# DLRM interaction tower: Gram by sample in four column groups, eleven tables by one-hot matmul, new order of work

## What was changed

Eleven tables are hot (1000 or 1250 rows each), of which the first chunk uses seven; a table of 1250 rows is made in three pieces (4, 3, 3 blocks) in place of two. Gathers go in batches of four tables through a ring of four row buffers. X is a ring of three tiles, and ps_hot has two banks. The Gram takes one matmul for each sample (26 by 26), whose output goes to one of four groups of 32 partitions, all in one PSUM bank; there are two steps of 64 samples in a tile. A tile's turns come in its own period, its Gram at the period's end, and the MLP runs half a chunk later. The Gram is stored by one DMA a tile; raw tables and weights land where their low parts will be.

```diff
-HOT_ROWS = ((3, 1000), (8, 1000), (10, 1000), (12, 1000), (14, 1000), (15, 1000), (21, 1000), (1, 1250))
+HOT_ROWS = ((3, 1000), (8, 1000), (10, 1000), (12, 1000), (14, 1000), (15, 1000), (21, 1000),
+            (1, 1250), (4, 1250), (9, 1250), (13, 1250))
-PIECE = KMAX // 2
+PARTS = {8: ((0, 4), (4, 8)), 10: ((0, 4), (4, 7), (7, 10))}
+PIECE = 4
+HOT = (7,) + (NH,) * (CHUNKS - 1)
-SLOTS = 8
+NQ = 32
+GSTEPS = 2
+GG = GT // GSTEPS
+XS = 3
+RS = 4
+def period_pieces(T):
+    c, t = divmod(T, TILES)
+    mine = [p for p in PIECES if p[0] == c]
+    after = [p for p in PIECES if p[0] == c + 1]
+    if t == 1:
+        return after[:len(after) // 2]
+    return mine if c == 0 else mine[len(mine) // 2:]
+SLOTS = 13
-XT_AT = {2: (0,), 4: (1,), 6: (2,), 7: tuple(range(3, TB))}
-Z_STEP, DENSE_STEP = 2, 3
-MLP_EVEN = {4: ("h1", 0), 5: ("h1", 1), 6: ("h1", 2), 7: ("h1", 3)}
-MLP_ODD = {4: ("h2", 0), 5: ("h2", 1), 7: ("y", 0)}
+Z_SLOT, DENSE_Z_SLOT, DENSE_SLOT = 9, 8, 10
+MLP_ODD = {0: ("h1", 0), 2: ("h1", 1), 4: ("h1", 2), 6: ("h1", 3)}
+MLP_EVEN = {1: ("h2", 0), 4: ("h2", 1), 7: ("y", 0)}
...
+def xt_at(T):
+    n, out = len(batches(T)), {}
+    for b in range(n):
+        out.setdefault((b + 1) * slots(T) // n - 1, []).append(b)
+    return out
...
-        rows = sb("rows", [P, NC, D])
-        X = sb("X", [P, 2, CHUNK * NV])
-        G = sb("G", [P, GM, GT])
+        rows = sb("rows", [P, RS, GB, D])
+        X = sb("X", [P, XS, P, NV])
+        G = sb("G", [P, NM, NQ])
...
-                for j in range(J):
-                    sp.dma_start(z_dram[T % 2, j, :, :, :],
-                                 G[j * NV:j * NV + NM, j * NM:(j + 1) * NM, :]).then_inc(g_stored, 16)
+                sp.dma_start(z_dram[T % 2, :, :, :, :].rearrange("j n m g -> (j n) (m g)"),
+                             G[:, :, :].rearrange("p m g -> p (m g)")).then_inc(g_stored, 16)
...
-            def gram(T, b):
-                k = STEPS * T + b
-                if b == 0:
-                    pe.wait_ge(hot_in_x, NH * (T // TILES + 1))
+            def gram(T, h):
+                if h == 0:
+                    pe.wait_ge(hot_in_x, TABLE_NO[T // TILES, HOT[T // TILES] - 1] + 1)
                     pe.wait_ge(dense_in_x, T + 1)
-                    pe.wait_ge(xt_in_x, TB * (T + 1))
-                if k >= 2:
-                    pe.wait_ge(gram_in_g, k - 1)
+                    pe.wait_ge(xt_in_x, BATCH_NO[T, len(batches(T)) - 1] + 1)
+                    if T == 0:
+                        pe.wait_ge(g_zero, 1)
+                if GSTEPS * T + h > 0:
+                    pe.wait_ge(gram_in_g, GSTEPS * T + h)
                 for i in range(GG):
-                    s0 = (GG * b + i) * J
-                    four = x_tile(T)[:, s0:s0 + J, :]
-                    last = nc.tensor.matmul(ps_g[0:GP, b % 2, i * GM:(i + 1) * GM],
-                                            four.rearrange("p j n -> p (j n)")[:, 0:GP], four[:, :, 1:NV],
-                                            start=True, stop=True)
+                    for j in range(J):
+                        one = x_tile(T)[:, NQ * j + GG * h + i, :]
+                        last = nc.tensor.matmul(ps_g[NQ * j:NQ * j + NM, i * NM:(i + 1) * NM], one[:, 0:NM],
+                                                one[:, 1:NV], start=True, stop=True)
                 last.then_inc(gram_done, 1)
...
             for T in range(NTILE):
-                for s in range(SLOTS):
-                    if c + 1 < CHUNKS:
-                        hot_piece(c + 1, *divmod(SLOTS * t + s, 2))
-                    if 2 * s < STEPS:
-                        gram(T, 2 * s)
-                        gram(T, 2 * s + 1)
-                    if T + 1 < NTILE:
-                        for b in XT_AT.get(s, ()):
-                            turn(T + 1, b)
+                for s in range(slots(T)):
+                    if s < len(pieces):
+                        hot_piece(*pieces[s])
+                    for b in xt_at(T).get(s, ()):
+                        turn(T, b)
                     if mlp_at(T, s):
-                        mlp_item(c - 1, *mlp_at(T, s))
+                        mlp_item(*mlp_at(T, s))
+                gram(T, 0)
+                gram(T, 1)
...
-            def gram_evac(T, b):
-                act.wait_ge(gram_done, STEPS * T + b + 1)
+            def gram_evac(T, h):
+                act.wait_ge(gram_done, GSTEPS * T + h + 1)
...
-                nc.scalar.copy(G[0:GP, :, GG * b:GG * (b + 1)],
-                               ps_g[0:GP, b % 2, 0:GG * GM].rearrange("p (i q) -> p q i", i=GG)
-                               ).then_inc(gram_in_g, 1)
+                nc.scalar.copy(G[:, :, GG * h:GG * (h + 1)],
+                               ps_g[:, 0:GG * NM].rearrange("p (i m) -> p m i", i=GG)).then_inc(gram_in_g, 1)
```

More of the change, by code:

```diff
@@ L16 @@
 NM = NV - 1
-HOT_ROWS = ((3, 1000), (8, 1000), (10, 1000), (12, 1000), (14, 1000), (15, 1000), (21, 1000), (1, 1250))
-HOT = tuple(t for t, _ in HOT_ROWS)
-COLD = tuple(t for t in range(NT) if t not in HOT)
-NH, NC = len(HOT), len(COLD)
+HOT_ROWS = ((3, 1000), (8, 1000), (10, 1000), (12, 1000), (14, 1000), (15, 1000), (21, 1000),
+            (1, 1250), (4, 1250), (9, 1250), (13, 1250))
+RANK = tuple(t for t, _ in HOT_ROWS) + tuple(t for t in range(NT) if t not in dict(HOT_ROWS))
+NH = len(HOT_ROWS)
 KP = 125
@@ L50, with slots, batches, gathered_until @@
 NPAIR = NV * (NV - 1) // 2
+PIECES = tuple((c, q, part) for c in range(CHUNKS) for q in range(HOT[c]) for part in range(len(PARTS[KT[q]])))
+PIECE_NO = {p: n for n, p in enumerate(PIECES)}
+TABLE_NO = {p: n for n, p in enumerate((c, q) for c in range(CHUNKS) for q in range(HOT[c]))}
+def period_pieces(T):
[6 more added lines that the diff above has]
+SLOTS = 13
+def slots(T):
+    return max(SLOTS, len(period_pieces(T)))
+def batches(T):
+    cold = range(HOT[T // TILES], NT)
+    return [cold[i:i + GB] for i in range(0, len(cold), GB)]
+BATCH_NO = {x: n for n, x in enumerate((T, b) for T in range(NTILE) for b in range(len(batches(T))))}
+def gathered_until(T, b):
+    k = BATCH_NO[T, b]
+    return 16 * sum(len(batches(TT)[bb]) for (TT, bb), n in BATCH_NO.items() if n <= k and n % RS == k % RS)
 Z_N = ((0, 1, 2, 3, 4, 18), (5, 6, 7, 8, 9, 10, 11, 24), (12, 13, 14, 15, 16, 17, 19, 20, 21, 22, 23, 25))
@@ L120, in dlrm_kernel @@
         w1_hi = sb("w1_hi", [P, ZK + 1, H1], F32R)
+        with nc.sbuf_tensor("w1_raw", [P, ZK + 1, H1], F32) as w1_raw:
+            pass
         w1_lo = sb("w1_lo", [P, ZK + 1, H1], F32R)
         w2_hi = sb("w2_hi", [P, M1, H2], F32R)
+        with nc.sbuf_tensor("w2_raw", [P, M1, H2], F32) as w2_raw:
+            pass
         w2_lo = sb("w2_lo", [P, M1, H2], F32R)
-        w_stage = sb("w_stage", [P, H1])
         w3_sb = sb("w3_sb", [P, M2])
@@ L165, in dlrm_kernel @@
         z_ones = sem("z_ones")
+        g_zero = sem("g_zero")
         iota_ready = sem("iota_ready")
@@ L250, in load_table @@
             def load_table(q):
[L251 to L256, removed]
+                src = hot_tables[q].rearrange("(p k) d -> p (k d)", k=KT[q])
+                for p0, p1 in ((0, 112), (112, KP)):
+                    sp.dma_start(table(tab_raw, q)[p0:p1, :], src[p0:p1, :]).then_inc(hot_loaded[q], 16)
@@ L274, in _ @@
             load_table(1)
-            load_ids(0, 2)
+            sp.dma_start(idx_sb[:, 1:NTILE, :], idx[:, 1:NTILE, :]).then_inc(idx_loaded[1], 16)
+            load_dense(0)
+            load_ids(2)
             load_table(2)
[L277 to L285, removed]
@@ L286, in _ @@
-            load_w(sp, 0)
+            load_ids(3)
+            for q in range(3, NH):
+                load_table(q)
+            for item in range(W_ITEMS):
+                load_w(item)
             sp.dma_start(w3_sb[:, :], w3.rearrange("(k p) o -> p (k o)", p=P), allow_slow_non_contiguous=True
@@ L290, in _ @@
                          ).then_inc(small_loaded, 16)
-            load_dense(1)
-            for q in range(IDS):
-                load_ids(1, q)
             sp.wait_ge(z_ones, 1)
+            n = IDS
             for T in range(NTILE):
                 c, t = divmod(T, TILES)
[L299 to L307, removed]
+                last = TABLE_NO[period_pieces(T)[-1][:2]] if period_pieces(T) else len(tables) - 1
+                upto = min(last + IDS, len(tables))
+                mine = list(range(n, upto))
+                n = max(n, upto)
+                for i in range(max(len(mine), len(Z_AT) if T > 0 else 0)):
+                    if T > 0 and i < len(Z_AT):
+                        if i == 0:
+                            store_g(T - 1)
+                        load_z(T - 1, i)
+                    if i % 4 == 3 or i >= len(Z_AT) or T == 0:
+                        if mine:
+                            load_ids(mine.pop(0))
+                for m in mine:
+                    load_ids(m)
+                if t == 1 and c + 1 < CHUNKS:
+                    load_dense(c + 1)
```

(175 more changed lines are left out.)

221 lines of the change are left out of this document (99 added, 122 removed).

## The program it belongs to

```python
# 2048 samples; 26 tables of 128 columns: 1 of 125000 rows, 8 of 12500, 10 of 1250, 7 of 1000
e = jnp.stack([tbl_0[ids[:, 0]], ..., tbl_25[ids[:, 25]]], axis=1)        # [2048, 26, 128]
all_vecs = jnp.concatenate([dense_proj[:, None, :], e], axis=1)           # [2048, 27, 128]
interactions = jnp.einsum('bnd,bmd->bnm', all_vecs, all_vecs)             # Gram of each sample
rows, cols = np.triu_indices(27, k=1)
z = jnp.concatenate([dense_proj, interactions[:, rows, cols]], axis=1)
h = jnp.concatenate([z, r_dense_proj], axis=1)                            # [2048, 607]
h = jnp.maximum(h @ W_top1 + b_top1, 0.0)                                 # 512
h = jnp.maximum(h @ W_top2 + b_top2, 0.0)                                 # 256
y = h @ W_top3                                                            # [2048, 1]
```

## Where the time went without the edit

| | |
|---|---|
| time, median of 3 runs | 436.15 us (433.4 to 436.25) |
| profiled execution | 437.6 us, its span 435.4 us |
| mean granted TensorE clock | 0.926 |
| PE busy | 356.6 us (82%), 2977 matmuls |
| GpSimd busy | 278.4 us (64%) |
| VectorE, ScalarE busy | 207.8 us (48%), 199.6 us (46%) |
| mean DMA rate | 99 GB/s |

### One profiled run, no edit

How to read it: one execution, slowest core, us unless ns; L and a number is a source line. 1 busy time by engine, 2 the same in 40 slices (tenths; PEclk the granted TensorE clock), 3 DMA queues, 4 the chain that set the end, 5 groups by cost and what they waited for, 6 DMA issues and landing times.

```text
span 435.4 us, 7778 instructions
## 1 busy us (share of the span) xinstructions
PE 356.6 (82%) x2977; PEld 349.6 (80%) x2977; DVE 207.8 (48%) x235; ACT 199.6 (46%) x384; POOL 278.4 (64%) x296
## 2 busy tenths in 40 slices
PE   0357379959789998999999999989999998949346
PEld 0346379858789998999999999989999897849346
DVE  2447465728164736473648273837474644010202
ACT  1133226644525662566456635664555455524201
POOL 6757601777777777777777777777777777760000
PEclk9868859998989998999999999999999999897759
DMA  3545612664443435454544444445545433240100
GB/s 99 175 146 162 188 65 67 159 111 119 75 138 71 131 65 147 68 138 68 147 77 125 73 146 74 128 75 139 86 120 91 112 83 92 60 100 4 45 4 2
DMA packets 50195, 43.27 MB, mean 99 GB/s; under 512 B 32568, under 2 KB 42248, under 8 KB 50160
## 3 DMA queue, kind: packets, MB, share of 16 engines
q0 software_dynamic: 9216, 18.89, 20.8%
q1 hardware_dynamic: 39968, 22.58, 19.0%
q10 hardware_dynamic: 976, 1.31, 1.1%
HBM read 37.20 MB, written 5.55 MB: 98 GB/s over the span
## 4 chain that ended last, share of the span: by engine, by line
PE 32%; POOL 28%; issue 15%; DMA 13%; SPq 8%; DVE 3%; ACT 1%; POOLq 0%; DVEq 0%
POOL rows L328 28%; PE ps_hot L344 12%; PE ps_g L370 7%; SPq L266 7%; DMA X<-tbl 4%; PE ps_m L376 3%; PE ps_m L378 3%; PE ps_m L377 3%; DMA z_dram<-G 3%; DMA rows<-tbl,idx_sb 3%; PE ps_xt L356 3%; DVE onehot L564 2%; DMA ids_b<-ids_rows 2%; DMA z_raw<-z_dram 1%; SPq L262 1%
## 5 line engine op out<-in xcount | busy, mean ns | idle before, releaser
L328 POOL DMA_INDIRECT rows<-tbl,idx_sb x288 | 277.5, 964 | 111.8 <-issue 85.6
L564 DVE TENSOR_TENSOR onehot<-ids_b,ps_row 125x1024 fp32r<-125x1024 int32 (+1 forms) x128 | 159.7, 1253 | 107.8 <-DMA ids_b<-ids_rows 67.3
L344 PE MATMUL ps_hot<-onehot,tab_hi 125*128 125x256 f32 x528 | 96.7, 310 | 52.5 <-DVE onehot L564 15.1
L344 PEld LDWEIGHTS ps_hot<-onehot,tab_hi 125*128 125x128 f32 x528 | 76.7, 203 | 56.6 <-issue 38.2
L370 PE MATMUL ps_g<-X 128*107 128x104 f32 x1024 | 109.1, 262 | 0.4 <-ACT X L463 0.4
L370 PEld LDWEIGHTS ps_g<-X 128*107 128x107 f32 x1024 | 105.6, 178 | 0.5 <-issue 0.5
L470 ACT COPY G<-ps_g 107x416 f32<-107x416 f32 x128 | 64.6, 507 | 55.1 <-PE ps_g L370 50.1
L344 PE MATMUL ps_hot<-onehot,tab_lo 125*128 125x256 f32 x528 | 89.4, 296 | 0.0
L344 PEld LDWEIGHTS ps_hot<-onehot,tab_lo 125*128 125x128 f32 x528 | 77.6, 204 | 0.3 <-DVE tab_lo L615 0.3
L463 ACT COPY X<-ps_xt 128x512 f32<-128x512 f32 (+1 forms) x80 | 50.3, 650 | 49.8 <-PE ps_xt L356 49.8
L457 ACT COPY X<-ps_hot 128x256 f32<-128x256 f32 x64 | 43.3, 677 | 28.5 <-PE ps_hot L344 26.0
(11 more groups left out here) (39 smaller groups left out, 171.2 us busy)
## 6 DMA issues: line engine op xcount, KB each, us to landing
ids_b<-ids_rows SPq DMA_DIRECT2D x64, 125.0 KB
z_dram<-G SPq DMA_DIRECT2D x64, 84.5 KB
rows<-tbl,idx_sb POOLq DMA_INDIRECT x288
X<-tbl SPq DMA_DIRECT2D x7, 500.0 KB
dense_x<-dense_t SPq DMA_DIRECT2D x8, 128.0 KB, 8.0
X<-tbl SPq DMA_DIRECT2D x1, 625.0 KB
h<-w_pairs ACTq DMA_DIRECT2D x2, 256.0 KB, 4.7
w_stage<-w_dense SPq DMA_DIRECT2D x1, 256.0 KB, 7.4
```

The lines of the kernel that those rows point to most:

```text
L328: pool.indirect_dma_start(rows[:, q, :], None, cold_tables[q], bass.IndirectOffsetOnAxis(ap=idx_sb[:, T, q:q + 1], axis=0)).then_inc(gathe ...
L344: last = nc.tensor.matmul(acc, w[0:KP, K0[q] + part * (KT[q] // 2) + i, :], onehot[0:KP, part, i, :], start=(part == 0 and i == 0 and w is ...
L564: nc.vector.tensor_tensor(onehot[0:KP, part, 0:n, :], ids_b[0:KP, k % IDS:k % IDS + 1, :].broadcast_to([KP, n, CHUNK]), ps_row[0:KP, row0: ...
```

## Expected

TensorE was to replace GpSimd as the bound at 24.4 us a tile: first two tiles done near 56 us, thirteen full tiles ending at 373, last tile 14, tail 32, about 419 us. Expected 422 us, range 392 to 468.

## Timing with the edit

Run time went up by 24.0%.

| | before | after |
|---|---|---|
| time, median | 435.77 us | 539.03 us |
| ratio, 95% interval | | 1.240 (1.232 to 1.247) |
| profiled execution, its span | 437.6, 435.4 us | 542.6, 539.9 us |
| mean granted TensorE clock | 0.926 | 0.834 |
| end of the Gram of tile 1 | 95.8 us | 97.3 us |

The end of a Gram is taken as the start of its last copy out of PSUM, in ScalarE's timeline. 14 x (29.44 - 21.97) = 104.6 us, which is the whole difference of the spans (104.5 us). So start and tail cost what they did before the change, and the loss is one of period, the time from the end of one tile's Gram to the end of the next.

A forecast was written before the change was run, and what follows sets the result against it.

The forecast's parts named there:

- the sum of a tile's period: Steady tile on TensorE: 18.0 us before the Gram, 4.1 us Gram, about 2.3 us new waits, together 24.4 us.
- The waits that the sum had: Last turn's copy before the Gram and one PSUM bank between its two halves: about 2.3 us a tile.
- full clock: TensorE's matmul spacings: taken from a run busy 23.4 of 24 us at full clock; no clock loss was added.
- the forecast of 419 us: Whole kernel: full tiles end at 373 us, last tile takes 14, tail 32; the stated expectation was 422 us.
- the last tile: End of the run: the last tile, without one-hot pieces, takes 14 us.
- A Gram matmul would take 16 ns where 26 to 30 was feared.: TensorE's Gram, 256 small matmuls: 16 ns each with partial overlap of the column groups, 4.1 us a tile.
- the feared case: Gram matmuls without overlap, 26 to 30 ns: period 27 to 28 us, 460 to 473 us; slower overall 0.36.
- GpSimd would stop being the bound.: GpSimd's gathers: 15 a tile make 18.7 us, against 18 making 22.4 us, so it stops being the bound.
- TensorE's 22.1 us of work a tile: TensorE, steady tile: one-hot 11.5, turns 2.2, MLP 4.3, so 18.0 us, plus a Gram of 4.1 us.
- A period is then 24.4 us, no shorter than before: Steady tile: period of 24.4 us, set against a period before the change read as about 24.4 us.
- The first two tiles done near 56 us, held by 38 gathers.: Start of the run: the first two tiles, held by 38 gathers, are done with their Gram near 56 us.
- VectorE just under the period.: VectorE's one-hot build: rises from 10 to 15 us a tile and stays just under the period.

## Afterwards

### Why the prediction was wrong

**Main cause.** The three more hot tables put more one-hot work on TensorE and VectorE than the saved gathers were worth, and the new order makes both engines wait for the transfers of z (the Gram on its way through DRAM to the MLP) and of the next dense block. With the new Gram and the new order, but eight tables, z read only after the next Gram and the dense block loaded first, the kernel took 431.8 us, 4.0 us under the kernel before. Three more hot tables add 59.3 us to that, and the two waits put back add 48.0 us: 107.3 - 4.0 = 103.3 us, the measured loss. The two parts are not independent: with the waits in place the tables cost 90.4 us, and with eight tables the waits cost 16.9 us. Two readings fit this, and no run tells them apart: the eleven tables' pieces and id loads stand before and behind the same wait, and the 18 gathers of the kernels with eight tables (22.4 us a tile) leave little to gain below their periods of 23.9 and 22.8 us.

How the 59.3 us arise: with the waits removed, eleven tables had a period of 25.9 us and eight one of 22.8 us, which makes 43.7 us over 14 tiles; the other 16 us are at the start (tile 1's Gram ends at 94.4 against 78.3 us). The period of 22.8 us is that of 18 gathers. With 15 gathers TensorE takes over: over 13 tiles it was busy 290.7 of 344.1 us, and of its idle time only 15.2 us were waits for one-hots, while 33.5 us lay before and inside the Gram. Busy time by stretches, a chunk of the kernel before, then the 13 full tiles (from the end of tile 1's Gram to the end of tile 14's) of the kernel after, and of the one with z read after the Gram and the dense block first (PE, PEld, DVE, ACT, POOL, granted clock):

```profile
180.00:223.70 43.70, 43.08 (x394) 42.91 (x393) 24.79 (x29) 24.53 (x49) 33.34 (x35) 1.00 0.48 105
```
```profile
97.30:488.70 391.40, 309.83 (x5220) 289.61 (x5220) 212.41 (x240) 123.48 (x229) 185.73 (x195) 0.85 0.33 79
```
```profile
94.40:438.50 344.10, 290.69 (x5219) 270.58 (x5219) 212.60 (x241) 123.31 (x228) 184.62 (x195) 0.97 0.37 90
```

The second and third do the same work. The 47.3 us between them are 19.1 us of slower matmuls (309.83 - 290.69, clock 0.85 against 0.97) and 28.2 us less idle time. So two fifths of what the waits cost came through the clock.

**The step that failed** is the sum of a tile's period: 22.1 us of TensorE's work and 2.3 us of waits, 24.4 us. Over the 13 full tiles the period was 30.1 us, 74 us more than forecast in all. TensorE's waits in the same 391.4 us of the kernel after (total, times, longest):

```profile
PE ps_hot L408 <- DVE onehot L622: 42.0, 43, 4.0
PE ps_g L434 <- ACT X L525: 16.8, 13, 3.0
PE ps_g L434 <- issue: 11.6, 13, 1.8
PE ps_g L434 <- ACT G L532: 9.6, 13, 0.9
```

- The waits that the sum had, before and inside the Gram, came to 38.0 us where it had 13 x 2.3 = 29.9: 8 us more. That is nearly right.
- It had no wait for one-hots. They were 42 us, 3.2 us a tile, and 15.2 us once z was read after the Gram and the dense block came first. Behind the longest of them VectorE itself waits for z: the prediction counted the engines' work and never followed the Gram's result through SyncE's single queue back to the engines that read it.
- It took full clock for granted. The clock was 0.85, and TensorE's work took 309.8 us where the sum had 13 x 22.1 = 287.3: 22.5 us more.

Of the 121 us by which the forecast of 419 us missed the profiled span, these are 74. Another 41 are the start (below), 7 the last tile (20.8 us for 14), and the tail was 2 us shorter than forecast.

Point by point:

- *A Gram matmul would take 16 ns where 26 to 30 was feared.* On the safe side: 128 of them in 2.01 us, the last itself 0.22 us long, make 14 ns each at the lower clock, and 127 in 1.25 us (the last 0.18) make 8.5 ns at the full one. With the old form in the new order the kernel took 575.1 us, 36 more. So the time went past the 460 to 473 us of the feared case, and by another way than that case: the small matmuls came at 8.5 to 14 ns, not at 26 to 30.
- *GpSimd would stop being the bound.* Right: it waited 160 us for TensorE. But room on GpSimd is worth nothing once TensorE sets the period.
- *TensorE's 22.1 us of work a tile (18.0 and a Gram of 4.1).* Right near full clock: 290.7 / 13 = 22.4 us at 0.97. In the kernel as changed it was 23.8 us. The Gram's share of 4.1 us was too high (3.3 us in the kernel at 0.97) and the rest a little too low.
- *"A period is then 24.4 us, no shorter than before".* The kernel before had 21.97 us, near its 18 gathers of 1.245 us each. 24.4 us was already 2.4 us worse a tile; the baseline was misread, and with the right one the same sum forecasts a loss in every period.
- *The first two tiles done near 56 us, held by 38 gathers.* Most of the gain that was forecast lay here. Measured 97.3 us. The start is held by TensorE, VectorE and the queue: the ids of the fifth table are loaded only after all tables and weights, and VectorE waits 21 us for them. The kernel before took 95.8 us to the same point, so this made the forecast too fast and the change no slower.
- *VectorE just under the period.* True of its busy time (212.4 / 13 = 16.3 us a tile), but with two one-hot buffers it can work only two pieces ahead, and it stood mostly 6 to 9 us in each Gram. Cutting its build to about a quarter gave 17 us by the median.

### What to carry to other kernels

Work moved from an engine at its limit to another pays only by the room that the other has: 18 gathers took 22.4 us, as long as the whole period of 22.0 us, but TensorE was busy 43.1 of 43.7 us of a chunk too. The three tables brought it 30 matmuls of 0.12 us a tile, 3.6 us, and the new Gram saved 3.1 us a tile (109.1 - 59.4 us in 16 tiles), so the one ate up the other. Follow each transfer through its queue as a chain of its own, from the producer to the first in-order engine that reads the result: a loop of store, 22 loads and a read in mid-period took 27 us of a tile, and no engine's busy time showed it. Read a result as late in an engine's order as its user allows, and when cutting either of two engines that wait for each other changes little, look for the third chain.

### What the runs showed of the hardware

- Small matmuls whose outputs go to four groups of 32 partitions in turn came every 8.5 ns at full clock (26 weight columns by 26 moving columns, two matmuls for each fp32 product) and every 14 ns at the lower one. TensorE's timeline in the kernel with the Gram between the next tile's one-hot pieces:

```profile
285.32 1.25 PE L434 MATMUL ps_g<-X 128*26 128x26 f32 x127
```

The Trainium skill, "TensorE: Matmul & The Clock Gate", Back-to-back issue gap, gives about 25 ns as the least distance of two matmuls of 1 to 64 columns. With outputs in four groups this trace does not agree: 8.5 ns is 2.9 times as fast. The Trainium skill, "TensorEngine Tiling (Array Packing)", Theoretical Speedup, says that four tiles with a dimension of 32 or less give up to four times, and the trace fits that. No run put the small outputs into one group, so that it is the groups that do it is not isolated.

- The clock fell to its lower level after two waits of about 1 us each, with one piece between them, and stayed there through a Gram in which TensorE was busy 3.89 of 5.70 us (337.4 to 343.1 us). It rose again 4.2 us after dense one-hot matmuls had resumed (343.1 to 347.3 us). Stretches of the kernel after, last columns granted clock, DMA share and GB/s:

```profile
314.00:330.00 16.00, 16.00 (x134) 15.73 (x134) 12.38 (x14) 7.07 (x14) 8.49 (x9) 1.00 0.42 97
...
333.90:337.40 3.50, 2.71 (x11) 2.31 (x11) 2.31 (x2) 1.65 (x4) 0.50 (x1) 0.50 0.20 66
337.40:343.10 5.70, 3.89 (x257) 3.55 (x257) 0.00 (x0) 0.51 (x1) 2.32 (x3) 0.50 0.14 40
343.10:348.40 5.30, 5.30 (x33) 5.30 (x30) 1.91 (x2) 1.20 (x2) 0.00 (x0) 0.60 0.27 91
348.40:361.00 12.60, 11.79 (x96) 11.14 (x94) 8.90 (x11) 5.01 (x8) 8.49 (x9) 1.00 0.40 94
```

That distance differs from tile to tile of the same run: after the Gram that ended at 311.8 us the clock was back within 1.7 us, after the one at 373.6 us within 1.0 us, and in the tile whose Gram ended at 283.6 us it rose inside the Gram:

```profile
279.00:280.80 1.80, 1.71 (x128) 1.61 (x128) 0.00 (x0) 0.00 (x0) 0.74 (x1) 0.52 0.33 82
283.00:283.60 0.60, 0.58 (x51) 0.55 (x51) 0.00 (x0) 0.00 (x0) 0.00 (x0) 1.00 0.00 0
```

So the small matmuls of the Gram do not always hold the clock down. What decides it was not isolated.

- Less work on TensorE can mean a lower clock. With half of the one-hot matmuls left out the mean granted clock fell from 0.834 to 0.788, and a one-hot matmul of the high part took 349 ns in the mean where it had taken 322.
